# A gated mixture-of-experts block on one core: two scalar gate loads moved forward in the load queue, and tanh with the gelu table moved forward on ScalarE

## The chip, the cores and the metric

One core of a Trainium2 chip runs the whole program. The metric is the device time of one execution in microseconds (us), the median of several runs. TensorE (PE) multiplies, VectorE (DVE) and ScalarE (ACT) do the elementwise work, GpSimd (POOL) small arithmetic and the indirect transfers, SyncE (SP) issues nearly all loads.

## What is computed

x has 4 batches of 256 rows of 256 columns, and ctx one 256x256 matrix for each batch. With f32 inputs:

```python
x = x + jnp.tanh(g_xattn[0]) * xattn(layernorm(x), ctx_2048)   # both operands rounded to fp8 by blocks of 128, then x @ ctx^T
x = x + jnp.tanh(g_ffn[0]) * moe(layernorm(x), ...)            # 8 experts, top 2, capacity 160, exact gelu, and a shared expert
```

The two gates are one f32 number each. They enter only as `tanh(g_xattn)`, a factor on the first product's scales, and `tanh(g_ffn)`, a factor on the weights of the experts' rows.

## The kernel before

The 1024 rows are 8 tiles of 128 partitions, two tiles to a batch. Every engine runs its own list of instructions in program order, and semaphores order them against each other.

**Loads.** SP issues four loads of x (line 326, 256 KB each, one for a batch), then the two gates (lines 327 and 328: one number of HBM written to 128 partitions, 0.5 KB each), then the shared expert's first weights (line 329), some sixteen small loads (line 346) and further weights. ACT's queue issues the four loads of ctx (line 397, 256 KB each) at the same time. A semaphore for each batch tells that x (`x_in`) or ctx (`c_in`) has landed; `gates_in` counts both gates.

**The first stage**, per batch b. DVE `load_stats(b)` (lines 1096 and 1099) takes mean and variance of x; POOL turns them into the negative mean (line 650) and the inverse deviation (lines 644 and 645); ACT `centre(b)` (line 489) subtracts the mean; DVE `x_scales(b)` (lines 1145 to 1151) finds the fp8 scale of each block; ACT `scale_x(b)` (line 495, destination xy) applies it; DVE `round_x(b)` (lines 1137 and 1139) prepares the rounding; PE transposes and rounds (lines 771 to 773). For ctx DVE `block_maxima(b)` (line 1108) and `ctx_scales` (lines 1126 and 1128) make the scales `c_rec`, ACT `scale_ctx(b)` (line 495, destination cy) applies them, and DVE `round_ctx(b)` (lines 1137 and 1139) follows. POOL `gated_scales` (line 658) multiplies the ctx scales with tanh of the first gate, and DVE `both_scales(b)` (line 1163) uses them.

DVE's list begins: load_stats(0), block_maxima(0), block_maxima(1), x_scales(0), load_stats(1), largest_of_columns(0), block_maxima(2), block_maxima(3), round_x(0), ctx_scales(0), load_stats(2), both_scales(0), largest_of_columns(1), load_stats(3), round_ctx(0), ctx_scales(1), x_scales(1), and so on. ACT's list begins: centre(0), scale_x(0), centre(1), wait for the gates, tanh (line 538), a gelu of two columns into `warm` (line 539, which brings gelu's function table), scale_ctx(0), centre(2), x_out(0), the first weights (line 405), scale_ctx(1).

**The rest.** The attention product is added to x, normalised again and transposed (`x2t_hi`, `x2t_lo`, line 1208); from there PE runs the up products (lines 742 to 744) and down products of the shared expert and of the 8 experts, three matmuls for each f32 product, until the end.

Of the kernel before, what the change touches and what calls it, by code (L numbers as in the profile page):

```python
# [16 lines left out]
def flamingo_moe_block(nc, x, ctx_2048, g_xattn, g_ffn, gate_w, w1, b1, w2, b2, wd, wu,  # L17
# [10 lines left out]
    B, S, D = x.shape  # L28
    T = B * S
    NT = T // P  # L30
    TB = S // P
    KD = D // P
    E, _, H = w1.shape
    R = wd.shape[2]
    TOPK = 2
# [37 lines left out]
    with stack:  # L73
# [220 lines left out]
        def wset(u):  # L294

            if is_shared(u):
                return 0 if u < NQ0 else E + 1
            return u - (NQ0 - 1)
# [23 lines left out]

        @block.sync
        def _(sp):
            for b in range(B):
                sp.dma_start(x_sb[:, TB * b:TB * (b + 1), :], xt_d[:, TB * b:TB * (b + 1), :]).then_inc(x_in[b], 16)  # L326
            sp.dma_start(gates[:, 0:1], g_xattn.rearrange(flat, a=1).broadcast_to([P, 1])).then_inc(gates_in, 16)
            sp.dma_start(gates[:, 1:2], g_ffn.rearrange(flat, a=1).broadcast_to([P, 1])).then_inc(gates_in, 16)
            sp.dma_start(w1_raw[:, :, :], sw1_d).then_inc(w1_in, 16)
            small = [  # L330
                (gw_raw[:, :, :], gate_w.rearrange("(k p) e -> p k e", p=P)),
                (wu_raw[LR:LR + 1, E, :], sb2.rearrange(flat, a=1)),
                (wu_raw[LR + 1:LR + 2, E, :], sb2.rearrange(flat, a=1)),
                (wu_raw[LR:LR + 1, E - 2:E, :], b2[E - 2:E, :].unsqueeze(0)),
                (wu_raw[LR + 1:LR + 2, E - 2:E, :], b2[E - 2:E, :].unsqueeze(0)),
                (bias_raw[0:E * FT, :], b1.rearrange("e (f p) -> (e f) p", p=P)),
                (bias_raw[E * FT:E * (FT + KD), :], b2.rearrange("e (f p) -> (e f) p", p=P)),
                (bias_raw[E * (FT + KD):NBIAS, :], sb1.rearrange("(f p) -> f p", p=P)),
                (wd_raw[:, E], swd.rearrange("(k p) r -> p k r", p=P)),
                (wd_raw[:, 0:E].rearrange("p e k r -> p (e k) r"), wd.rearrange("e (k p) r -> p (e k) r", p=P)),  # L340
            ]
            for c in range(3):
                rows = slice(c * R, (c + 1) * R)
                small += [(wu_raw[rows, 0:E, :], wu.rearrange("e r d -> r e d")), (wu_raw[rows, E, :], swu)]
            for dst, src in small:
                sp.dma_start(dst, src).then_inc(small_in, 16)
            sp.dma_start(w2_raw[:, :, :], sw2_d).then_inc(w2_in, 16)
            for b in range(B):

                sp.wait_ge(x2_done, b + 1)  # L350
                sp.dma_start(x2_rows[S * b:S * (b + 1), :].rearrange("(t p) d -> p t d", p=P),
                             x2[:, TB * b:TB * (b + 1), :]).then_inc(rows_out, 16)
            sp.dma_start(acc_rows[S * (B - 1):T, :].rearrange("(t p) d -> p t d", p=P), x_sb[:, NT - TB:NT, :]).then_inc(acc_out, 16)

            sp.dma_start(x2_rows[T:T + DUMP, :], x_rows[0:DUMP, :]).then_inc(rows_out, 16)
            sp.dma_start(acc_rows[T:T + DUMP, :], x_rows[0:DUMP, :]).then_inc(acc_out, 16)

            def load_w1(u, src):

                sp.wait_ge(w1_lo_done, wset(u) * KD)  # L360
                sp.dma_start(w1_raw[:, :, :], src).then_inc(w1_in, 16)

            def load_w2(u, src):
                sp.wait_ge(w2_lo_done, wset(u) * 2)
                sp.dma_start(w2_raw[:, :, :], src).then_inc(w2_in, 16)

            def keep_rows(q):

                sp.wait_ge(acc_free, KD * (q + 1))
                sp.dma_start(acc_rows[S * q:S * (q + 1), :].rearrange("(t p) d -> p t d", p=P),  # L370
                             x_sb[:, TB * q:TB * (q + 1), :]).then_inc(acc_out, 16)

            load_w1(NQ0, w1_d[0])
            load_w2(NQ0, w2_d[0])
            keep_rows(0)
            load_w1(NQ0 + 1, w1_d[1])
            keep_rows(NQ0 - 2)
            load_w2(NQ0 + 1, w2_d[1])
            keep_rows(NQ0 - 1)
            for e in range(2, E):  # L380
                load_w1(NQ0 + e, w1_d[e])
                load_w2(NQ0 + e, w2_d[e])
            load_w1(UNITS - 1, sw1_d)
            load_w2(UNITS - 1, sw2_d)
            sp.wait_ge(added[E - 1], 16 * CH)
            for t in range(TB):
                i = NT - TB + t
                sp.dma_start(x_sb[:, i, :], acc_rows[i * P:(i + 1) * P, :]).then_inc(base_in[t], 16)
            rest = S * (B - 1)
            sp.dma_start(out_rows[0:rest, :], acc_rows[0:rest, :]).then_inc(stored, 16)  # L390
            sp.wait_ge(stored, 16 * (TB + 1))
# [3 lines left out]
        def _(act):  # L395
# [89 lines left out]
            def centre(b):  # L485

                act.wait_ge(neg_mean_done, b + 1)
                for i in range(TB * b, TB * (b + 1)):
                    act.activation(xy[:, i, :], x_sb[:, i, :], ACT.Identity, bias=neg_mean[:, i:i + 1]).then_inc(xc_done, 1)

            def scale_blocks(b, dst, src, gain, done):
                for i in range(TB * b, TB * (b + 1)):
                    for k in range(KD):
                        cut = slice(k * P, (k + 1) * P)
                        last = act.activation(dst[:, i, cut], src[:, i, cut], ACT.Copy, scale=gain[:, i, k:k + 1])
                last.then_inc(done, 1)

            def scale_ctx(b):
                act.wait_ge(c_rec_done, min(b, 1) + 1)
                scale_blocks(b, cy, ctx_sb, c_rec, cy_done)  # L500

            def scale_x(b):
                act.wait_ge(x_gain_done, b + 1)
                scale_blocks(b, xy, xy, x_gain, xy_done)
# [27 lines left out]


            centre(0)
            scale_x(0)
            centre(1)
            act.wait_ge(gates_in, 32)
            act.activation(tanh_g[:, :], gates[:, :], ACT.Tanh).then_inc(tanh_done, 1)
            act.activation(warm[:, :], gates[:, :], ACT.Gelu)
            scale_ctx(0)  # L540
            centre(2)
            x_out(0)
# [525 lines left out]
        def _(dve):  # L1068
# [46 lines left out]
            def largest_of_columns(g):  # L1115

                _, n = BLOCKS[g]
                dve.wait_ge(columns_ps, g + 1)
                dve.tensor_reduce(c_top[0:n, g:g + 1], COLUMNS[g][0:n], AX.X, ALU.max).then_inc(c_top_done, 1)
# [420 lines left out]
```

## Time and profile before

| | us |
|---|---|
| median of 3 runs (234.84 to 234.96) | 234.91 |
| the profiled execution | 234.97 |
| its span, first to last instruction | 233.2 |
| PE busy | 217.1 (93%) |
| DVE busy | 183.8 (79%) |
| ACT busy | 146.7 (63%) |
| POOL busy | 98.1 (42%) |

The profile comes from one execution; 1.8 us of its time lie around the span. Times in rows are us from the start of the span. PE is busy nearly all the time from 31.66 us on; before that the engines wait for loads and for each other, and DVE is the fullest of them. "Landing" of a transfer is the time from the start of its issue to its completion being signalled.

### The profile page before, as it was taken

The page shows a single profiled execution, that of the slowest core. Times are in us where ns is not written, and L with a number is a line of the kernel's source. Part 1 is how long each engine was busy: PE and PEld are TensorE (multiplying, and loading weights), DVE is VectorE, ACT ScalarE, POOL GpSimd, SP SyncE. Part 2 cuts the span into 40 slices and gives each one's busy share as a digit, 9 for nine tenths or more (in the row PEclk, how much of TensorE's full clock was granted, in tenths as well). Part 3 has the DMA queues.
Part 4 walks back from the last instruction along what each step waited for, and adds up shares of the span by engine and source line. Part 5 has one row for each costly group of instructions (what it writes and reads, how often), then busy time and mean ns, then how long its engine had stood idle before and what let it go on. Part 6 is the DMA issues. An engine that isn't in the chain of part 4 may idle for free.

```text
span 233.2 us, 4413 instructions
## 1 busy us (share of the span) xinstructions
PE 217.1 (93%) x1642; PEld 207.8 (89%) x1642; DVE 183.8 (79%) x385; ACT 146.7 (63%) x297; POOL 98.1 (42%) x94
## 2 busy tenths in 40 slices
PE   4665968999998999999999999999999999999995
PEld 2454866999998999999999999999999999999995
DVE  2989998998969489779969996895895896993541
ACT  2599979852576585667457584675665865813460
POOL 3350602300058997223000888587360452546600
PEclk9997699999999999999999999999999999999999
DMA  7799101149322602921731947848557349665551
GB/s 215 249 232 238 49 0 45 48 157 318 113 79 75 233 3 74 353 93 56 238 124 41 352 82 184 290 48 216 213 59 256 108 55 306 110 179 60 55 184 45
DMA packets 26124, 34.02 MB, mean 146 GB/s; under 512 B 4492, under 2 KB 22854, under 8 KB 26056
## 3 DMA queue, kind: packets, MB, share of 16 engines
q1 hardware_dynamic: 20760, 27.20, 36.3%
q0 software_dynamic: 3968, 5.25, 13.7%
q10 hardware_dynamic: 1376, 1.31, 1.7%
q8 instruction: 13, 0.21, 0.4%
q14 instruction: 7, 0.06, 0.1%
HBM read 28.77 MB, written 6.55 MB: 151 GB/s over the span
## 4 chain that ended last, share of the span: by engine, by line
PE 75%; DVE 14%; DMA 3%; ACT 3%; issue 2%; SPq 1%; POOL 0%; DVEq 0%; ACTq 0%
PE ps L742 23%; PE ps L743 22%; PE ps L744 22%; DMA gates<-in_g_ffn_dram 3%; PE ps L939 2%; PE ps L954 2%; DVE w_lo L1218 2%; PE ps L899 1%; DVE power L1137 1%; DVE cq_t L1344 1%; DVE x_sb L1186 1%; ACT xg L524 1%; DVE x_max L1145 1%; SPq L326 1%; PE ps L814 1%
## 5 line engine op out<-in xcount | busy, mean ns | idle before, releaser
L460 ACT ACTIVATE gl<-ps,bias_t 128x320 f32<-128x320 f32 (+1 forms) x96 | 48.6, 511 | 47.1 <-PE ps L744 46.8
L717 POOL DMA_INDIRECT acc_rows<-y_sb,tok_idx x24 | 43.6, 1817 | 56.3 <-DVE y_sb L1296 42.0
L1254 DVE TENSOR_TENSOR h_lo<-gl,h_hi 128x640 fp32r<-128x640 f32 (+1 forms) x48 | 37.3, 780 | 6.9 <-ACT h_hi L445 5.7
L704 POOL DMA_INDIRECT xg<-x_rows,tok_idx x24 | 27.6, 1152 | 33.9 <-DVE tok_idx L1354 19.4
L742 PE MATMUL ps<-xgt_hi,w_hi 128*128 128x320 f32 x128 | 40.3, 315 | 0.7 <-DVE xgt_lo L1282 0.7
L743 PE MATMUL ps<-xgt_lo,w_hi 128*128 128x320 f32 x128 | 39.6, 309 | 0.0
L744 PE MATMUL ps<-xgt_hi,w_lo 128*128 128x320 f32 x128 | 39.6, 309 | 0.0
L1252 DVE CAST h_hi<-gl 128x640 fp32r<-128x640 f32 x32 | 16.4, 511 | 17.1 <-ACT gl L460 16.9
L1218 DVE TENSOR_TENSOR w_lo<-w_raw,w_hi 128x1024 fp32r<-128x1024 f32 x20 | 23.6, 1218 | 3.5 <-ACT w_hi L405 3.5
L742 PEld LDWEIGHTS ps<-xgt_hi,w_hi 128*128 128x128 f32 x128 | 24.1, 188 | 0.9 <-DVE xgt_lo L1282 0.9
L743 PEld LDWEIGHTS ps<-xgt_lo,w_hi 128*128 128x128 f32 x128 | 24.1, 188 | 0.0
L744 PEld LDWEIGHTS ps<-xgt_hi,w_lo 128*128 128x128 f32 x128 | 24.1, 188 | 0.0
L405 ACT ACTIVATE w_hi<-w_raw 128x1024 fp32r<-128x1024 f32 x20 | 20.2, 1054 | 4.3 <-DMA w_raw<-in_L_ffn_w_dram 4.3
L742 PE MATMUL ps<-x2t_hi,w_hi 128*128 128x256 f32 x64 | 18.7, 292 | 2.8 <-DVE x2t_lo L1208 1.8
L742 PE MATMUL ps<-w_hi,h_hi 128*128 128x256 f32 (+1 forms) x72 | 20.7, 287 | 0.3 <-issue 0.3
L743 PE MATMUL ps<-w_lo,h_hi 128*128 128x256 f32 (+1 forms) x72 | 20.3, 282 | 0.0
L744 PE MATMUL ps<-w_hi,h_lo 128*128 128x256 f32 (+1 forms) x72 | 20.2, 281 | 0.0
L744 PE MATMUL ps<-x2t_hi,w_lo 128*128 128x256 f32 x64 | 18.0, 281 | 0.0
L743 PE MATMUL ps<-x2t_lo,w_hi 128*128 128x256 f32 x64 | 18.0, 281 | 0.0
L742 PEld LDWEIGHTS ps<-x2t_hi,w_hi 128*128 128x128 f32 x64 | 12.1, 189 | 3.5 <-DVE x2t_lo L1208 1.9
L742 PE MATMUL ps<-h_hi,w_hi_b 128*128 128x320 f32 x48 | 15.1, 315 | 0.0
L742 PE MATMUL ps<-h_hi,w_hi 128*128 128x320 f32 x48 | 15.1, 314 | 0.0
(204 smaller groups left out, 614.1 us busy)
## 6 DMA issues: line engine op xcount, KB each, us to landing
w_raw<-in_L_ffn_w_dram SPq DMA_DIRECT2D x16, 1024.0 KB, 5.7
w_raw<-in_L_ffn_sw_dram SPq DMA_DIRECT2D x4, 1024.0 KB, 7.0
x_sb<-in_x_dram SPq DMA_DIRECT2D x4, 256.0 KB, 4.8
ctx_sb<-in_ctx_dram ACTq DMA_DIRECT2D x4, 256.0 KB, 5.3
x_rows<-x SPq DMA_DIRECT2D x4, 256.0 KB, 2.1
acc_rows<-x_sb SPq DMA_DIRECT2D x4, 256.0 KB
wu_raw<-in_L_ffn_wu_dram SPq DMA_DIRECT2D x3, 256.0 KB
out_dram<-acc_rows SPq DMA_DIRECT2D x1, 768.0 KB, 5.2
```

Of the source, the lines that this page charges most:

```text
L405: act.activation(w1_hi[:, k, :], w1_raw[:, k, :], ACT.Copy).then_inc(w1_hi_done, 1)
L460: act.activation(gl[par][:, f, 0:n], src[:, 0:n], ACT.Gelu, bias=bias_t[:, c:c + 1]).then_inc(gelu_done, 1)
L704: pool.indirect_dma_start(out=xg[0:n, (e % 2) * CH + c, :], out_offset=None, in_=x2_rows[:, :], in_offset=bass.IndirectOffsetOnAxis(ap=tok ...
L717: pool.indirect_dma_start(out=acc_rows[:, :], out_offset=bass.IndirectOffsetOnAxis(ap=tok_idx[0:n, col:col + 1], axis=0), in_=y_sb[0:n, e ...
L742: pe.matmul(dst, hi, x_hi, start=first, stop=False)
L743: pe.matmul(dst, hi, x_lo, start=False, stop=False)
L744: return pe.matmul(dst, lo, x_hi, start=False, stop=last)
L939: last = pe.transpose(dispatch_bank(e, g)[:, spot:spot + n], xg[0:n, par * CH + c, k * P:(k + 1) * P], ident_f[0:n, 0:n])
L954: last = pe.transpose(bank[0:n, spot:spot + P], yt[:, d, c * P:c * P + n], ident_f[:, :])
L1218: dve.tensor_tensor(w1_lo[:, k, :], w1_raw[:, k, :], w1_hi[:, k, :].bitcast(f32), ALU.subtract).then_inc(w1_lo_done, 1)
L1252: dve.tensor_copy(hi, src).then_inc(h_hi_done, 1)
L1254: dve.tensor_tensor(lo, src, hi.bitcast(f32), ALU.subtract).then_inc(h_split, 1)
```

## The change

On SP the two gate loads are issued behind the load of the first batch's rows instead of behind all four. On ACT the wait for the gates, tanh and the gelu that brings the table stand between centre(0) and scale_x(0) instead of behind centre(1). No instruction is added or removed.

```diff
@@ -322,10 +322,14 @@
-            for b in range(B):
+            def load_rows(b):
                 sp.dma_start(x_sb[:, TB * b:TB * (b + 1), :], xt_d[:, TB * b:TB * (b + 1), :]).then_inc(x_in[b], 16)
+
+            load_rows(0)
             sp.dma_start(gates[:, 0:1], g_xattn.rearrange(flat, a=1).broadcast_to([P, 1])).then_inc(gates_in, 16)
             sp.dma_start(gates[:, 1:2], g_ffn.rearrange(flat, a=1).broadcast_to([P, 1])).then_inc(gates_in, 16)
+            for b in range(1, B):
+                load_rows(b)
             sp.dma_start(w1_raw[:, :, :], sw1_d).then_inc(w1_in, 16)
@@ -532,11 +536,11 @@
             centre(0)
-            scale_x(0)
-            centre(1)
             act.wait_ge(gates_in, 32)
             act.activation(tanh_g[:, :], gates[:, :], ACT.Tanh).then_inc(tanh_done, 1)
             act.activation(warm[:, :], gates[:, :], ACT.Gelu)
+            scale_x(0)
+            centre(1)
             scale_ctx(0)
             centre(2)
             x_out(0)
```

## Rows read from the trace of the kernel before

**Rows 1.** The page: its first line, and the ending chain's shares by engine.
```profile
span 233.2 us, 4413 instructions
...
PE 75%; DVE 14%; DMA 3%; ACT 3%; issue 2%; SPq 1%; POOL 0%; DVEq 0%; ACTq 0%
```
**Rows 2.** The ending chain, 0 to 15 us: start, duration, what.
```profile
3.33 7.79 DMA gates<-in_g_ffn_dram
...
11.14 0.20 ACT tanh_g L538
...
11.37 1.28 ACT L539
...
14.06 0.44 DVE power L1137
```
**Rows 3.** ACT's timeline to 15 us: start, duration, line, operation, tiles, count, wait.
```profile
0.80 2.06 ACTq L397 DMA_DIRECT2D ctx_sb<-in_ctx_dram  x4
...
5.48 0.91 ACT L489 ACTIVATE xy<-x_sb,neg_mean 128x256 f32<-128x256 f32 x2 [1.31 <-POOL neg_mean L650]
8.13 1.28 ACT L495 ACTIVATE xy<-xy,x_gain 128x128 f32<-128x128 f32 x4 [1.75 <-DVE x_gain L1151]
9.32 0.89 ACT L489 ACTIVATE xy<-x_sb,neg_mean 128x256 f32<-128x256 f32 x2
...
12.77 1.26 ACT L495 ACTIVATE cy<-ctx_sb,c_rec 128x128 f32<-128x128 f32 x4
```
**Rows 4.** DVE's timeline, 6 to 14 us.
```profile
6.01 0.69 DVE L1108 TENSOR_REDUCE c_max<-ctx_sb 128x4 f32<-128x512 f32 x1 [0.28 <-DMA ctx_sb<-in_ctx_dram]
6.61 0.68 DVE L1145 TENSOR_REDUCE x_max<-xy 128x4 f32<-128x512 f32 x1
...
8.02 0.74 DVE L1096 BATCH_NORM_STATS2 stats<-x_sb 128x6 f32<-128x256 f32 x2
...
9.07 1.46 DVE L1108 TENSOR_REDUCE c_max<-ctx_sb 128x4 f32<-128x512 f32 x2
10.45 0.42 DVE L1137 TENSOR_SCALAR power<-xy 128x512 int32<-128x512 int32 x1
...
11.43 0.18 DVE L1128 RECIPROCAL c_rec<-c_unit 128x4 f32<-128x4 f32 x1
...
13.29 0.29 DVE L1099 BATCH_NORM_AGGREGATE mean_var<-stats 128x2 f32<-128x6 f32 x2
```
**Rows 5.** DVE's waits, 13.6 to 40 us: total, times, longest.
```profile
DVE x L1201 <- POOL rstd L645: 1.1, 1, 1.1
DVE power L1137 <- ACT cy L495: 0.5, 1, 0.5
```
**Rows 6.** PE's timeline at the first up product.
```profile
31.66 0.38 PE L742 MATMUL ps<-x2t_hi,w_hi 128*128 128x256 f32 x1 [1.75 <-DVE x2t_lo L1208]
```
**Rows 7.** SP's timeline, the four issues of x.
```profile
0.79 1.98 SPq L326 DMA_DIRECT2D x_sb<-in_x_dram  x4
```
**Rows 8.** Single issues, batches 0, 1, 1, 3, 3, second gate; last: landing us.
```profile
x_sb<-in_x_dram SPq DMA_DIRECT2D x1, 256.0 KB, 3.4
...
x_sb<-in_x_dram SPq DMA_DIRECT2D x1, 256.0 KB, 4.3
ctx_sb<-in_ctx_dram ACTq DMA_DIRECT2D x1, 256.0 KB, 4.7
...
x_sb<-in_x_dram SPq DMA_DIRECT2D x1, 256.0 KB, 6.4
ctx_sb<-in_ctx_dram ACTq DMA_DIRECT2D x1, 256.0 KB, 7.5
...
gates<-in_g_ffn_dram SPq DMA_DIRECT2D x1, 0.5 KB, 7.8
```
**Rows 9.** DMA queues, 8.5 to 10 us: packets, MB, share of 16 engines (q1 SP, q10 ACT).
```profile
q1 hardware_dynamic: 148, 0.02, 8.4%
q10 hardware_dynamic: 15, 0.01, 1.6%
```
**Rows 10.** Busy time of each engine, 76 to 233 us.
```profile
76.00:233.00 157.00, 154.53 (x1130) 152.39 (x1128) 119.25 (x203) 93.28 (x170) 75.11 (x43) 1.00 0.54 149
```

## Prediction

> **What bounds the kernel now.** I read the page's chain first: PE holds 75% of it and DVE 14% [rows 1], so most of the 233.2 us can't be touched by two early loads. The windows say the same: from 76 us on PE is busy 154.53 of 157 us [rows 10]. PE's first up product starts at 31.66 and was released by DVE's x2t_lo [rows 6]; whatever moves DVE's first 31 us moves that start, and the rest follows as a block. So the question is one of the first stage alone.
>
> There I read the chain in order of time. It runs through the second gate's load, issued at 3.33 and landed 7.79 later, at 11.12; then tanh at 11.14, a table load of 1.28 at 11.37, the scaling of ctx into cy, and DVE's rounding of it at 14.06 [rows 2]. This makes the gate look like an 8 us matter. The timelines show how little hangs on it. DVE was busy up to 13.29 + 0.29 = 13.58 and could then have taken the rounding at once; it began at 14.06 [rows 2, 4]. Its waits list exactly that hole, 0.5 us for cy, and between 13.6 and 40 us only one other, 1.1 us for POOL, which itself waits for DVE and so moves with it [rows 5]. DVE works without a hole from 14.06 until that wait. **What the late gate costs is 0.48 us, not 8**, and no more than this can come back behind it.
>
> **Part 1, tanh and the table moved on ScalarE.** From tanh's start to the first cy instruction is 12.77 - 11.14 = 1.63 us [rows 2, 3]: tanh, table load, warm gelu. They go into the hole between centre(0), which ends at 5.48 + 0.91 = 6.39, and scale_x(0), which starts at 8.13 when DVE's x_gain is there: 1.74 us [rows 3]. 1.63 fits if the gates have landed by 6.50. Behind scale_x(0) there is more cover: its 1.28 us must only be over by 10.45, when DVE wants xy for round_x(0) [rows 3, 4], so a landing up to 10.45 - 1.28 - 1.63 = 7.54 costs DVE nothing. Behind the waiting tanh on ACT's list now stand scale_x(0), centre(1) and scale_ctx(0); before, only scale_ctx(0) and what follows did. With tanh out of the way scale_ctx(0) waits for c_rec, 11.43 + 0.18 = 11.61 [rows 4], takes 1.26 and ends by 12.9, ahead of 13.58. POOL's gated scales also want tanh, but they come behind the same c_rec, so they gain and lose nothing. Gain of this part by itself: **0.48 us**, all on DVE.
>
> A table load is followed by nothing here: 11.37 + 1.28 = 12.65, and the warm gelu and cy have run by 12.77 plus their own time [rows 2, 3]. The Trainium skill ("ScalarE: Activation LUTs", What ACT_TABLE_LOAD costs) gives 1.28 us for the load and a drain of 1.38 us with it, 2.66 in all. By that figure, as an estimate, the move would need 3.0 us instead of 1.63 and would overrun the hole; the trace shows the 1.28 and no drain behind it.
>
> **Part 2, when the gates land.** Four x loads are issued at 0.79 and about 0.5 us apart, and so are those of ctx from 0.80 [rows 3, 7]. x of batch 0 lands at 0.79 + 3.4 = 4.19, that of batch 1 at 1.29 + 4.3 = 5.59, that of batch 3 at about 2.30 + 6.4 = 8.70 [rows 7, 8]. The gates then needed 11.12 - 8.70 = 2.42 us behind the load ahead of them, for 1 KB. That isn't a matter of bytes: between 8.5 and 10 us q1 handled 148 packets and used 8.4% of the engines' time, so single packets of the gates trickle [rows 9]. I carry the 2.42 over: behind batch 0 the second gate lands at 4.19 + 2.42 = 6.61. scale_x(0) would start at 6.61 + 1.63 = 8.24 instead of 8.13, inside the 7.54 bound. Its ends: 4.19 plus nothing on the one side, double (9.0) on the other, since this time ctx is being moved beside it.
>
> **Part 3, x of batches 1 to 3.** They are issued two issues (1 us) later and stand in q1 behind the 2.42 us. Batch 1 comes to 4.19 + 2.42 + (5.59 - 4.19) = 8.01; DVE wants it at 8.02 [rows 4]. Batch 3 comes to 8.70 + 2.42 = 11.1, wanted about 0.7 before 13.29. Cost taken as nil, but with no cover at all for batch 1: every 0.1 us later than 8.02 is 0.1 us of DVE.
>
> **Part 4, ctx of batch 1.** DVE waited 0.28 us for it and started at 6.01 [rows 4], so its landing (about 1.3 + 4.7 = 6.0 [rows 8]) decides already: any later landing shifts block_maxima(1), x_scales(0), load_stats(1) and all that DVE does behind them, and DVE has no hole up to 13.58 to take it up. Before, the gates ran when ctx was almost in. After, they run while the engines move ctx of batch 1. What does that cost? The trace has one meeting of the two. Batch 1 of ctx landed 0.4 behind batch 1 of x (6.0 against 5.59). Batch 3 landed at about 2.36 + 7.5 = 9.86 against 8.70, 1.16 behind [rows 8], although q10 had only 15 packets to go after 8.5 [rows 9]. So **the last few ctx packets that met the gates were held by about 0.75 us**: they took their turns with packets that trickle. Ends for ctx of batch 1: below nothing, as it no longer shares with x of batch 1 (then DVE's 0.28 us hole closes, for at most 0.2, as x_max waits for centre(0), 6.39); above, the whole 2.42 us. I take 0.8, next to the one measured meeting, since far more packets meet but the engines also serve q10 alone between the two gates.
>
> The Trainium skill ("DMA: Bandwidth & Descriptors", Queues, rings and completion order) says that a transfer's completion is a strongly ordered write, which lands only after every earlier write of that DMA engine, across its queues. That speaks against the change: a ctx transfer couldn't report before the gate writes that started ahead of its end on the same engines. The trace's 9.86 for batch 3 agrees with it.
>
> **The sum.** Delay of ctx of batch 1: +0.80. With it x of batch 1 is wanted at 8.82 and tanh's bound becomes 8.34, so parts 1 to 3 stay covered. Hole before round_ctx(0) closed: -0.48. Net about **+0.3 us**: DVE's steady work starts at 13.58 + 0.8 = 14.38 instead of 14.06, and up products start near 32.0. Against the profiled 234.97 that is 235.3; the median lies 0.06 below the profiled run, so **235.2**. 0.2% of this kernel, about what a measurement can tell from no change, is 0.47 us; the forecast is inside it.
>
> **Rivals.**
> A (the forecast): gate packets hold ctx of batch 1 by 0.3 to 1.2 us. 234.7 to 235.6, likeliest 235.2. For it: the 9.86 landing. Against it: one case only, and seen at the tail.
> B: the gates pass without holding anything. Then the 0.48 comes back in full: 234.91 - 0.48 = 234.4, or 234.2 with the 0.2 of an earlier ctx. For it: 8.4% use [rows 9], the engines have time. Against it: x of batch 1 at 8.01 has no margin, and 0.2 lost there gives 234.6.
> C, slower: the ctx traffic stretches the gates themselves. Doubled, they land at 9.0; scale_x(0) then runs 10.65 to 11.93, and round_x(0) waits 1.48 from 10.45 [rows 4]; less the 0.48, +1.0: 235.9. It decides from a landing of 7.54 on, plus whatever ctx of batch 1 is late. For it: ACT now puts the x path behind the gates. Against: 0.93 us of slack, 6.61 to 7.54.
> D: the table load holds ScalarE longer in its new place, as if a second load of 1.28 [rows 2] ran. From 6.61 scale_x(0) would end at 10.8, 0.35 past 10.45; with B's gain 234.8. Against it: only one load follows tanh now. The skill's drain, named above, would act in this way.
> E: the start moves as in B, but the gain is lost to another hole before 31.66 that the shift opens, say ACT or PE late by as much: 234.9.
>
> **How the numbers follow.** A 0.50 (within 0.2% 0.30, slower 0.19, faster 0.01), B 0.34 (faster 0.22, within 0.12), C 0.10 (slower), D 0.02 and E 0.04 (within 0.2%). Faster by over 0.2%: 0.23; within: 0.48; slower: 0.29. The range reaches from B's 234.3 to C's 236.0.
>
> **What would show it.** In the profile after: the wait of DVE for ctx of batch 1, now 0.28 us and its start at 6.01; A wants a start near 6.8, B 5.7 to 6.1. tanh's start, 6.6 to 7.5 in A and B, 9 in C. The rounding of cy on DVE: 14.4 in A, 13.6 in B, 15.0 in C, without a wait for cy in any. The first up product: 32.0, 31.2 or 32.6. I am wrong if both block_maxima(1) and load_stats(1) start no later than before, or if a hole behind 14 us swallows the shift.

## The result and the profile after

| | before | after |
|---|---|---|
| median, us | 234.94 (234.84 to 234.96) | 237.03 (236.64 to 237.32) |
| profiled execution, its span | 234.97, 233.2 | 237.28, 235.5 |

The changed kernel takes 1.0089 of the time before, 95% interval 1.0070 to 1.0107: 2.1 us slower, where 235.2 was forecast and 234.3 to 236.0 given as the range. Lines of the changed kernel are numbered 4 higher from the queue on.

The page's first line and the ending chain's shares after, against [rows 1]:

```profile
span 235.5 us, 4413 instructions
...
PE 74%; DVE 16%; DMA 4%; ACT 2%; issue 2%; SPq 1%; POOL 0%; DVEq 0%; ACTq 0%
```

PE's first up product, against [rows 6]:

```profile
33.96 0.39 PE L746 MATMUL ps<-x2t_hi,w_hi 128*128 128x256 f32 x1 [1.75 <-DVE x2t_lo L1212]
```

It starts 33.96 - 31.66 = 2.30 us later, and the span is 235.5 - 233.2 = 2.3 longer. So the loss is made ahead of that matmul and carried to the end unchanged. DVE's timeline shows where, against [rows 4] and the last of [rows 2]:

```profile
7.56 0.69 DVE L1112 TENSOR_REDUCE c_max<-ctx_sb 128x4 f32<-128x512 f32 x1 [1.71 <-DMA ctx_sb<-in_ctx_dram]
8.16 0.68 DVE L1149 TENSOR_REDUCE x_max<-xy 128x4 f32<-128x512 f32 x1
...
11.09 0.75 DVE L1100 BATCH_NORM_STATS2 stats<-x_sb 128x6 f32<-128x256 f32 x2 [1.44 <-DMA x_sb<-in_x_dram]
...
12.15 1.26 DVE L1112 TENSOR_REDUCE c_max<-ctx_sb 128x4 f32<-128x512 f32 x2
13.34 0.41 DVE L1141 TENSOR_SCALAR power<-xy 128x512 int32<-128x512 int32 x1
...
16.37 0.41 DVE L1141 TENSOR_SCALAR power<-cy 128x512 int32<-128x512 int32 x1
```

One wait in DVE's list has grown and one is new. ctx of batch 1 comes 7.56 - 6.01 = 1.55 us later (a wait of 1.71 instead of 0.28), and then x of batch 1 makes DVE wait 1.44 us more: load_stats(1) starts at 11.09 instead of 8.02, 3.07 late. The pair of ctx maxima behind it no longer waits inside (1.26 us instead of 1.46), so round_x(0) is 13.34 - 10.45 = 2.89 late. The hole before the rounding of cy, listed as 0.48, is closed as forecast. From round_x(0) to that rounding DVE now takes 16.37 - 13.34 = 3.03 us instead of 14.06 - 10.45 = 3.61, so the closing is worth 0.58: without a wait DVE's next row starts a little before the one ahead of it ends (16.37 against 16.17 + 0.29 = 16.46 here). What is left is 16.37 - 14.06 = 2.31 us, the whole difference.

ScalarE's timeline, against [rows 2, 3]:

```profile
8.89 0.20 ACT L540 ACTIVATE tanh_g<-gates 128x2 f32<-128x2 f32 x1 [2.38 <-DMA gates<-in_g_ffn_dram]
9.11 1.28 ACT L541 ACT_TABLE_LOAD   x1
10.40 0.20 ACT L541 ACTIVATE warm<-gates 128x2 f32<-128x2 f32 x1
10.51 1.26 ACT L499 ACTIVATE xy<-xy,x_gain 128x128 f32<-128x128 f32 x4
...
14.52 1.28 ACT L499 ACTIVATE cy<-ctx_sb,c_rec 128x128 f32<-128x128 f32 x4 [1.24 <-DVE c_rec L1132]
```

The gates landed at 8.87, 2.25 us earlier than before and 2.26 later than forecast (6.61). scale_x(0) ended at 11.77, and DVE asked for it at 13.34 only: ScalarE's new wait cost nothing here, because DVE was later still.

The landings of the single transfers after (us from issue; ctx of batch 1, the second gate, x of batch 1), against [rows 8]:

```profile
ctx_sb<-in_ctx_dram ACTq DMA_DIRECT2D x1, 256.0 KB, 6.2
...
gates<-in_g_ffn_dram SPq DMA_DIRECT2D x1, 0.5 KB, 7.1
...
x_sb<-in_x_dram SPq DMA_DIRECT2D x1, 256.0 KB, 8.8
```

And the queues between 5 and 6 us after (packets, MB, share of 16 engines):

```profile
DMA packets 102, 0.05 MB, mean 52 GB/s; under 512 B 51, under 2 KB 102, under 8 KB 102
...
q10 hardware_dynamic: 54, 0.05, 25.5%
q1 hardware_dynamic: 48, 0.00, 2.2%
```

In this microsecond the gates' queue, q1, moved 48 packets, the ctx queue 54, and both together 52 GB/s. The ctx packets went nearly one for one with the gates' packets. The Trainium skill ("DMA: Bandwidth & Descriptors", Queues, rings and completion order) says that a DMA engine takes turns between the queues that have work for it; 48 against 54 agrees with that. The counts aren't as close everywhere: between 4 and 5 us they are 89 and 116, at 111 GB/s. That the gates' own pace is what slows the turns is a reading of these counts; other_addresses, below, shows that the number of small packets isn't.

### The profile page after: what moved, and what is told of

Same layout as the page of the kernel before. It is cut to its first block, busy times and chain, and to the rows that moved or that the text cites. A ratio compares the mean times of both kernels' runs of the same rounds, so it can differ in the third digit from the quotient of the medians.

```text
span 235.5 us, 4413 instructions
## 1 busy us (share of the span) xinstructions
PE 216.7 (92%) x1642; PEld 207.2 (88%) x1642; DVE 183.7 (78%) x385; ACT 146.9 (62%) x297; POOL 98.3 (42%) x94
## 4 chain that ended last, share of the span: by engine, by line
PE 74%; DVE 16%; DMA 4%; ACT 2%; issue 2%; SPq 1%; POOL 0%; DVEq 0%; ACTq 0%
PE ps L746 22%; PE ps L747 22%; PE ps L748 22%; DMA x_sb<-in_x_dram 4%; PE ps L943 2%; PE ps L958 2%; DVE w_lo L1222 2%; DVE stats L1100 2%; PE ps L903 1%; DVE power L1141 1%; DVE cq_t L1348 1%; DVE x_sb L1190 1%; ACT xg L528 1%; DVE x_max L1149 1%; PE ps L818 1%
```

## The experiments

Two theories after the result. **Theory 1:** the gates' packets trickle, and wherever they run they hold the transfers behind them on their queue and those beside them on the same DMA engines; in the new place these are x and ctx of batch 1. **Rival:** ScalarE's new order costs, since scale_x(0) now waits for tanh and a table. A second question is why the packets trickle. Each kernel's ratio is against runs of the kernel before on the same chip (235.0 there).

### The two moves one by one

queue_only undoes ScalarE's move:

```diff
             centre(0)
-            act.wait_ge(gates_in, 32)
-            act.activation(tanh_g[:, :], gates[:, :], ACT.Tanh).then_inc(tanh_done, 1)
-            act.activation(warm[:, :], gates[:, :], ACT.Gelu)
             scale_x(0)
             centre(1)
+            act.wait_ge(gates_in, 32)
+            act.activation(tanh_g[:, :], gates[:, :], ACT.Tanh).then_inc(tanh_done, 1)
+            act.activation(warm[:, :], gates[:, :], ACT.Gelu)
```

> SP's order as changed, ScalarE's order as before. Theory 1 (the gates' packets hold ctx of batch 1 and all of x of batch 1): block_maxima(1) near 7.5, load_stats(1) near 11.1 as in the changed kernel; tanh, table and cy on ScalarE run 13.2 to 16.1 and DVE wants cy at 16.4, so ScalarE's order decides nothing: 237.0 us, 236.6 to 237.4. Rival (tanh's place on ScalarE is what costs): with the old place back the loss is gone, 234.9.

Measured: 236.91, ratio 1.0075 (1.0055 to 1.0096). DVE's timeline of it:

```profile
7.53 0.69 DVE L1112 TENSOR_REDUCE c_max<-ctx_sb 128x4 f32<-128x512 f32 x1 [1.55 <-DMA ctx_sb<-in_ctx_dram]
...
10.96 0.75 DVE L1100 BATCH_NORM_STATS2 stats<-x_sb 128x6 f32<-128x256 f32 x2 [1.34 <-DMA x_sb<-in_x_dram]
...
16.24 0.41 DVE L1141 TENSOR_SCALAR power<-cy 128x512 int32<-128x512 int32 x1
```

The same two waits and the same loss with ScalarE as it was. The rival falls: the order of the loads is the whole loss.

act_only is the other half: the kernel before with ScalarE's new order.

> ScalarE's order as changed, SP's order as before. Theory 1: loads land as before (ctx of batch 1 at 6.0, gates at 11.1); scale_x(0) then runs 12.8 to 14.05 and round_x(0) on DVE waits from 10.45 to 14.1, +3.6, less the hole of 0.48 that closes: 238.0 us. Rival (ScalarE's place alone is what the change lost): 237.0.

Measured: 238.05, ratio 1.0125 (1.0106 to 1.0143). ScalarE's tanh and DVE's round_x(0) in it:

```profile
11.14 0.20 ACT L536 ACTIVATE tanh_g<-gates 128x2 f32<-128x2 f32 x1 [4.68 <-DMA gates<-in_g_ffn_dram]
```
```profile
14.06 0.43 DVE L1137 TENSOR_SCALAR power<-xy 128x512 int32<-128x512 int32 x1 [3.05 <-ACT xy L495]
```

With the gates where they were, ScalarE sits 4.68 us before tanh and DVE 3.05 us for xy. So ScalarE's move isn't harmless; it needs an early gate, and in the changed kernel it is covered only because DVE waits for loads anyway.

### Why the gates trickle

other_addresses loads two columns of 128 different numbers, 4 KB apart, in the same places, packets and bytes. The gates then hold other numbers, and the output with them:

```diff
-            sp.dma_start(gates[:, 0:1], g_xattn.rearrange(flat, a=1).broadcast_to([P, 1])).then_inc(gates_in, 16)
-            sp.dma_start(gates[:, 1:2], g_ffn.rearrange(flat, a=1).broadcast_to([P, 1])).then_inc(gates_in, 16)
+            sp.dma_start(gates[:, 0:1], sw1_d[:, 0, 0:1], allow_slow_non_contiguous=True).then_inc(gates_in, 16)
+            sp.dma_start(gates[:, 1:2], sw1_d[:, 1, 0:1], allow_slow_non_contiguous=True).then_inc(gates_in, 16)
```

> As changed, but the two early loads take 128 different numbers from HBM, 4 KB apart, instead of one number 128 times (so the gates hold other numbers, and the output with them). Theory 1a (any 256 packets of 4 bytes trickle): as the changed kernel, gates near 8.9, load_stats(1) near 11, 237.0 us. Theory 1b (they trickle because all read one address): gates near 6, ctx of batch 1 before 6.6, load_stats(1) near 8.3, 234.5 to 235.0 us.

Measured: 234.10, ratio 0.9954 (0.9937 to 0.9972), 2.9 us below the changed kernel. Its second early load, its queues between 4 and 5 us and then between 5 and 6 us, and DVE:

```profile
gates<-in_L_ffn_sw_dram SPq DMA_DIRECT2D x1, 0.5 KB, 3.7
...
DMA packets 525, 0.35 MB, mean 351 GB/s; under 512 B 183, under 2 KB 525, under 8 KB 525
...
q10 hardware_dynamic: 359, 0.35, 100.4%
q1 hardware_dynamic: 166, 0.00, 9.3%
...
DMA packets 332, 0.32 MB, mean 321 GB/s; under 512 B 19, under 2 KB 332, under 8 KB 332
...
q1 hardware_dynamic: 180, 0.18, 55.4%
q10 hardware_dynamic: 152, 0.14, 44.9%
```
```profile
5.07 1.25 DVE L1112 TENSOR_REDUCE c_max<-ctx_sb 128x4 f32<-128x512 f32 x2
...
7.82 0.74 DVE L1100 BATCH_NORM_STATS2 stats<-x_sb 128x6 f32<-128x256 f32 x2
...
13.10 0.41 DVE L1141 TENSOR_SCALAR power<-cy 128x512 int32<-128x512 int32 x1
```

The second load, again 128 packets of 4 bytes, now lands 3.7 us after issue instead of 7.1, and both waits on DVE are gone. Between 4 and 5 us 166 small packets pass on q1 while ctx moves 359 of its own, 351 GB/s in all where the changed kernel had 111; between 5 and 6 us, with the small loads nearly through, x and ctx stream at 321 GB/s where it had 52. So neither the size nor the number of the packets makes them slow; what differs is the addresses that they read, and in the changed kernel all 128 read one number. That the gates lie in another array of HBM isn't the cause by itself: one_number_each, below, reads the same two numbers once each, and they don't hold anything up. The change would have gained with such a load.

These rows come from an execution that took 235.70; four of the six took 234.03 to 234.11. Its first up product starts at 30.68, 0.98 us before that of the kernel before, so the first stage gained as it should. Its extra 1.6 us are lost later: two loads of the experts' weights, 8.95 and 9.37 us long, stand in its ending chain, and in the kernel before none does. Why they were slow isn't known.

consecutive reads 128 neighbouring numbers, 512 bytes of HBM, for each gate (`b1[0, 0:P]` and `b1[0, P:2 * P]`), so that here too the gates hold other numbers:

> As changed, but each early load takes 128 neighbouring numbers (512 bytes of HBM) instead of one number 128 times (so the gates hold other numbers). If only reads of the very same word queue up: gates near 5.5, load_stats(1) near 7.8, 234.1 us as with the numbers 4 KB apart. If reads of one small stretch of HBM do: gates 7 to 9, load_stats(1) 9 to 11, 235.5 to 237.

Measured: 234.61, ratio 0.9982 (0.9973 to 0.9991). DVE waits for ctx of batch 1 again, but half as long:

```profile
6.44 0.69 DVE L1112 TENSOR_REDUCE c_max<-ctx_sb 128x4 f32<-128x512 f32 x1 [0.82 <-DMA ctx_sb<-in_ctx_dram]
...
13.73 0.41 DVE L1141 TENSOR_SCALAR power<-cy 128x512 int32<-128x512 int32 x1
```

It lies between the two answers expected: no number is read twice, yet the second load takes 4.8 us (issued at 1.8, landed at 6.6) where the spread one took 3.7. So in these loads near addresses cost a little, and one address much more.

### How much of it, and where

one_gate leaves out the second gate's load and makes both factors from the first gate.

```diff
-            sp.dma_start(gates[:, 1:2], g_ffn.rearrange(flat, a=1).broadcast_to([P, 1])).then_inc(gates_in, 16)
...
-            act.wait_ge(gates_in, 32)
-            act.activation(tanh_g[:, :], gates[:, :], ACT.Tanh).then_inc(tanh_done, 1)
-            act.activation(warm[:, :], gates[:, :], ACT.Gelu)
+            act.wait_ge(gates_in, 16)
+            act.activation(tanh_g[:, :], gates[:, 0:1].broadcast_to([P, 2]), ACT.Tanh).then_inc(tanh_done, 1)
+            act.activation(warm[:, :], gates[:, 0:1].broadcast_to([P, 2]), ACT.Gelu)
```

> As changed, but only the first gate is loaded, to 128 partitions as before, and both factors are made from it (the second gate is left out). Theory 1 (128 reads of one number cost some 2.3 us of the queue, and hold ctx beside them): gate near 6.4, ctx of batch 1 near 6.6 instead of 7.5, x of batch 1 near 8.7 instead of 11.1, less the hole of 0.48: 235.0 to 235.5 us. Rival (the first such load costs all): 236.5 to 237.

Measured: 235.98, ratio 1.0041 (1.0025 to 1.0056).

```profile
7.97 0.69 DVE L1111 TENSOR_REDUCE c_max<-ctx_sb 128x4 f32<-128x512 f32 x1 [2.21 <-DMA ctx_sb<-in_ctx_dram]
...
9.98 0.75 DVE L1099 BATCH_NORM_STATS2 stats<-x_sb 128x6 f32<-128x256 f32 x2
```

Half the reads, half the loss, but more than the 235.0 to 235.5 expected, and not where I put it. One gate holds ctx of batch 1 as long as two do (7.97 against 7.56; 6.6 was expected); what the second adds is the lateness of x of batch 1, for which DVE doesn't wait here.

behind_x1 puts the gates one place later, behind x of batch 1, with ScalarE's old order.

> The gate loads one place later, behind x of batch 1, and ScalarE's order as before. Theory 1: ctx and x of batch 1 land as before (6.0 and 5.6), but the gates now hold ctx of batches 2 and 3: block_maxima(3) from 9.8 to about 11.3, round_ctx(0) near 15.1, 236.0 us. Rival (only x of batch 1 behind the gates costs): 234.5.

Measured: 235.14, ratio 1.0012 (1.0001 to 1.0022).

```profile
10.24 0.69 DVE L1113 TENSOR_REDUCE c_max<-ctx_sb 128x4 f32<-128x512 f32 x1 [0.41 <-DMA ctx_sb<-in_ctx_dram]
...
13.89 0.41 DVE L1142 TENSOR_SCALAR power<-cy 128x512 int32<-128x512 int32 x1
```

One place further back the loss is gone, and the gain of the closed hole with it. ctx of batch 3 is held to 10.2, not to the 11.3 expected. The gates cost least where what they hold is wanted late.

### A load that doesn't trickle

one_number_each loads each gate as one packet to one partition, and a matmul with a row of ones spreads both; the other lines are as changed.

```diff
-            sp.dma_start(gates[:, 0:1], g_xattn.rearrange(flat, a=1).broadcast_to([P, 1])).then_inc(gates_in, 16)
-            sp.dma_start(gates[:, 1:2], g_ffn.rearrange(flat, a=1).broadcast_to([P, 1])).then_inc(gates_in, 16)
+            sp.dma_start(gate_row[:, 0:1], g_xattn.rearrange(flat, a=1)).then_inc(gates_in, 16)
+            sp.dma_start(gate_row[:, 1:2], g_ffn.rearrange(flat, a=1)).then_inc(gates_in, 16)
...
             column_maxima(0)
+            pe.wait_ge(gates_in, 32)
+            pe.wait_ge(one_row_done, 1)
+            pe.matmul(GATES, one_row[:, :], gate_row[:, :], start=True, stop=True).then_inc(gates_there, 1)
             stay_busy(14)
...
+            dve.memset(one_row[:, :], 1.0).then_inc(one_row_done, 1)
             load_stats(0)
```

`GATES` is `ACC[0][:, 0:2]`, and tanh and warm read it behind `gates_there`.

> As changed, but each gate is loaded as one packet to one partition, and one matmul of a row of ones (set by DVE before its first wait) spreads both to 128 partitions in PSUM, from where tanh reads. Theory 1: 2 packets instead of 256, so x and ctx land as before within 0.3 us, the gates before 6.5, tanh and the table fit ahead of scale_x(0) at 8.1 to 8.3, the hole of 0.48 before round_ctx(0) closes: 234.4 us, 234.2 to 234.7. Rival (what costs is the place of two more transfers ahead of x of batch 1, not their packets): 236 to 237.

Measured: 234.15, ratio 0.9969 (0.9955 to 0.9983); once more on another chip:

> one_number_each once more, beside the same kernel with the old orders on one chip. Theory: what it had over before_one_number (0.7 us, on different chips) is the order of the loads: with x of batch 1 issued 1 us later ctx of batch 1 lands near 5.2 instead of 6.0 and DVE's 0.28 us wait for it is gone. 234.2, 0.3 to 0.5 below before_one_number. Rival (a difference between chips): both the same.

234.19, ratio 0.9959 (0.9941 to 0.9976). This version beats both kernels. Its ScalarE and DVE (of one_number_each):

```profile
6.72 0.17 ACT L543 ACTIVATE tanh_g<-ps 128x2 f32<-128x2 f32 x1 [0.32 <-PE ps L995]
...
8.27 1.26 ACT L502 ACTIVATE xy<-xy,x_gain 128x128 f32<-128x128 f32 x4
```
```profile
5.08 1.25 DVE L1118 TENSOR_REDUCE c_max<-ctx_sb 128x4 f32<-128x512 f32 x2
...
13.18 0.41 DVE L1147 TENSOR_SCALAR power<-cy 128x512 int32<-128x512 int32 x1
```

tanh and the table do fit: scale_x(0) ends at 8.27 + 1.26 = 9.53, and DVE's round_x(0) starts at 10.14. The rounding of cy starts 14.06 - 13.18 = 0.88 us earlier than in the kernel before. Of this 10.45 - 10.14 = 0.31 was gained ahead of round_x(0), where the waits for ctx of batches 1 and 3 have gone, and the other 0.57 is the closed hole. PE's first up product starts 31.66 - 30.77 = 0.89 earlier.

Is ScalarE's new order needed for it? one_number_old_act is the same with tanh behind centre(1) again.

> one_number_each with ScalarE's order as before: tanh behind centre(1). Theory 1: tanh, table and cy then run from about 10.2 to 13.1, and DVE wants cy at 13.2, so ScalarE's new place is worth nothing: the time of one_number_each within 0.2 us, 234.2. Rival (the table's new place is worth the hole of 0.48): 234.6 to 234.7.

Measured: 234.27, ratio 0.9959 (0.9941 to 0.9978), next to one_number_again on the same chip. Its new place is worth nothing that can be measured.

And the new place of the loads? before_one_number has both old orders and only the single packets; 234.2 was expected of it.

> The kernel before in both orders, with each gate loaded as one packet and spread by a matmul, as in one_number_each. Theory 1: the gates land near 9.0 behind x of batch 3, tanh and table run from 10.2 behind centre(1), cy is there by 13.2 when DVE wants it: 234.2 us, so neither move is needed. Rival (the earlier place is worth something once the load is cheap): 234.6 to 234.9.

Measured: 234.90, ratio 1.0001 (0.9986 to 1.0015), no gain. Again, beside one_number_again on one chip:

> before_one_number once more, beside one_number_each on one chip. Theory: the hole of 0.48 before round_ctx(0) is closed and the waits for ctx of batches 1 and 3 (0.3 and 0.2) stay: 0.3 to 0.5 under the kernel before if x of batch 0 lands as there, 234.5 to 234.7. Rival: nothing is gained, 235.0.

234.83, ratio 0.9984 (0.9965 to 1.0002): 0.64 above one_number_again, and not clear of the kernel before. Its DVE:

```profile
6.05 0.69 DVE L1114 TENSOR_REDUCE c_max<-ctx_sb 128x4 f32<-128x512 f32 x1 [0.28 <-DMA ctx_sb<-in_ctx_dram]
...
10.02 0.69 DVE L1114 TENSOR_REDUCE c_max<-ctx_sb 128x4 f32<-128x512 f32 x1 [0.25 <-DMA ctx_sb<-in_ctx_dram]
...
13.67 0.41 DVE L1143 TENSOR_SCALAR power<-cy 128x512 int32<-128x512 int32 x1
```

The waits for ctx stay, 0.28 and 0.25, and the rounding of cy is 0.4 earlier, not 0.9. So the early place is worth something after all, and in the way that the prediction named at the lower end of Part 4 and in rival B: with two cheap transfers ahead of it x of batch 1 is issued at 1.96 instead of 1.29, and ctx of batch 1 lands sooner after its issue. First the line of one_number_each, then that of before_one_number_again:

```profile
ctx_sb<-in_ctx_dram ACTq DMA_DIRECT2D x1, 256.0 KB, 3.9
...
ctx_sb<-in_ctx_dram ACTq DMA_DIRECT2D x1, 256.0 KB, 4.7
```

The 0.4 us are found again in the execution that was profiled: its first up product starts at 31.25, 0.41 earlier than before, and it took 234.57 against 234.97. But it is one of the faster of twelve (234.35 to 235.29), and the median shows only 0.19 of it; what holds the others back stays open.

## Why the prediction was wrong

**What bounds the kernel: held.** PE's first up product moved by 2.30, the span by 2.3.

**Part 1, ScalarE: held in its size, for another reason.** The move took 10.51 - 8.89 = 1.62 us (forecast 1.63), and the hole of 0.48 closed; that was worth 0.58, where the prediction allowed no more than 0.48. Its bound of 7.54 for the gates was passed at 8.87, and still nothing waited, as DVE was 2.89 late itself. The warm gelu followed the table load within 0.01 us in its new place too, so no drain like the 1.38 us of the Trainium skill ("ScalarE: Activation LUTs", What ACT_TABLE_LOAD costs) showed.

**Part 2, the gates' landing: failed.** I carried the 2.42 us over from a place where they ran nearly alone. Beside ctx they took 8.87 - 4.31 = 4.56 us behind x of batch 0. Rival C had just this, doubled to 9.0, as a case of 0.10.

**Part 3, x of batch 1: the step that failed most.** It was put at 8.01 and its cost at nil, with the remark that it had no cover at all. It landed at 11.07: the gates' extra 2.26, and some 0.8 beyond; DVE waited 1.44 us for it. Of the error against the forecast, 2.0 us in the place of the cy rounding (16.37 against 14.38), 0.75 is ctx (below) and the rest is this wait, less some 0.2 that DVE saved behind it. Part 2 gave the gates' landing ends of 4.19 and 9.0, but Part 3 took only its middle. C had the right gates and priced them through ScalarE alone, 235.9; through x of batch 1 queued behind them, 9.0 + 1.4 = 10.4 instead of 8.02 less the 0.48, the same rival would have read 236.8. The lesson is in that omission: when a rival moves one landing, every transfer behind it on the queue has to be priced again. The prediction's last sentence, on what would prove it wrong, asks for starts no later than before or for a hole behind 14 us, and neither came; it was the rounding of cy that told, at 16.37 beyond A's 14.4 and C's 15.0.

**Part 4, ctx of batch 1: right mechanism, half the size.** 0.80 was taken and 1.55 measured, within the ends given (nothing to 2.42). The sentence that leaned on ordered completion in the Trainium skill ("DMA: Bandwidth & Descriptors", Queues, rings and completion order) names less than what happened: ctx's data packets themselves went slowly, 54 in a microsecond.

**"It isn't a matter of bytes" held; why was left open.** The rows gave 148 packets at 8.4% of the engines' time. I treated a trickle as a fixed 2.42 and didn't ask what sets its pace. other_addresses and consecutive show it: the addresses that are read, and one number read 128 times is the slowest of the three.

## What to carry to other kernels

A small load isn't cheap because it is small: ask how many packets it makes, whether they read one place, and what is queued behind and beside it. A number for all partitions was better loaded once here and spread on the chip: in the early place 234.15 against 237.03, and in the late one, 234.83 to 234.90, nothing was lost. When moving a load forward, list what it passes and price each of those at the new rate, not only the load's own landing.

## What was not expected of the hardware

The second of two loads of 128 packets of 4 bytes each landed 3.7 us after issue from addresses 4 KB apart, 4.8 from 512 neighbouring bytes, and 7.1 from one number, all in the same place of the queue. Whether the memory or the way in which a repeated source is read sets the last pace wasn't told apart, though the neighbouring bytes repeat nothing and are slowed too. And while the packets of one number trickle, the transfers of another queue slow down with them: between 4 and 5 us 116 packets of ctx passed beside 89 of q1, 111 GB/s in all, where 359 passed beside 166 small packets from spread addresses, 351 GB/s; at the slowest, between 5 and 6 us, it was 54 beside 48, 52 GB/s.
